# Projecting each expert's V three times stacked, and masking it out of PSUM

### Which function is being tuned?

```python
def _encoder_layer(x, iw, ib, ow, ob, l1w, l1b, l2w, l2b, n1w, n1b, n2w, n2b):
    b, s, d = x.shape                     # 16 images, 36 tokens, 256 features
    hd = d // H                           # 16 heads of 16
    qkv = x @ iw.T + ib
    q, k, v = jnp.split(qkv, 3, axis=-1)
    ...
    attn = jax.nn.softmax(scores, axis=-1)
    o = jnp.einsum('bhqk,bhkd->bhqd', attn, v).transpose(0, 2, 1, 3).reshape(b, s, d)
    o = o @ ow.T + ob
    x = _layernorm(x + o, n1w, n1b)
    ff = jax.nn.relu(x @ l1w.T + l1b) @ l2w.T + l2b
    return _layernorm(x + ff, n2w, n2b)
...
expert_outs = jax.vmap(_encoder_layer, in_axes=(None, 0, ...))(x, in_proj_w, ...)   # 4 experts
return jnp.einsum('be,ebsd->bsd', gate_weights * mask, expert_outs)
```

### Which lines change?

For every expert V is projected by two products of one image each, from `xt3` into both halves of the bank `a_bank[2]` (108 partitions), and `values` masks it from PSUM. The copy by ScalarE, the 18 transfers, their two tiles and semaphores go. The second half projection has a place of its own in TensorE's order. As V now takes the whole bank, base moves to the second half of `a_bank[0]`: both its products run after the gate's transpose, and TensorE waits for `base_ready` ahead of the transposes of expert 1's probabilities, which write that bank.

```diff
--- before.py
+++ after.py
@@ -272,9 +272,6 @@
...
-        v_tok = late_part(D)
-        v_copies = late_part(IMG, D, partitions=STACK * TOK)
-
         k_sb = late_part(HEADS, HD, partitions=P)
         v_sb = late_part(HD, HEADS, partitions=P)
         qt = sb("qt", [P, C, PADDED])
@@ -330,7 +327,6 @@
             sem(n) for n in ("gate_t_full", "gate_t_ready", "base_full", "base_ready"))
         first_k_full, first_k_copied = sem("first_k_full"), sem("first_k_copied")
         eqk_full, eqk_copied, ev_full, ev_ready = (sem(n) for n in ("eqk_full", "eqk_copied", "ev_full", "ev_ready"))
-        ev_copied, ev_dma = sem("ev_copied"), sem("ev_dma")
         eqk_t_full, q_ready, k_ready = sem("eqk_t_full"), sem("q_ready"), sem("k_ready")
         scores_full, scores_in, exp_ready, p_t_full, p_t_ready = (
             sem(n) for n in ("scores_full", "scores_in", "exp_ready", "p_t_full", "p_t_ready"))
@@ -417,13 +413,6 @@
             sp.wait_ge(sum_full, 4)
             sp.dma_start(res_rows.rearrange("p a b c -> p (a b c)"),
                          residuals.rearrange("a b c -> (a b c)").partition_broadcast(T)).then_inc(residual_dma, 16)
-            for e in range(1, EXPERTS):
-
-                sp.wait_ge(ev_copied, e)
-                sp.wait_ge(ev_ready, e)
-                for i in range(IMG):
-                    for s in range(STACK):
-                        sp.dma_start(v_copies[TOK * s:TOK * (s + 1), i], v_tok[toks_of[i]]).then_inc(ev_dma, 16)
             sp.wait_ge(acc_ready, EXPERTS)
             sp.dma_start(out, acc[:]).then_inc(out_dma, 16)
             sp.wait_ge(out_dma, 16)
@@ -762,20 +751,15 @@
                 wait_weight(f"e{e}_qkv")
                 project(qk_banks(e)[0][0:T, :], xt, f"e{e}_qkv", 3 * D, slice(0, 2 * D)).then_inc(eqk_full, 1)
 
-            def project_first_v(i):
-
-                pe.wait_ge(stacked, 1)
+            def project_v(e, i):
+
                 for k in range(C):
                     last = nc.tensor.matmul(a_bank[2][0:STACK * TOK, D * i:D * (i + 1)],
                                             xt3[:, IMG * k + i].rearrange("p s t -> p (s t)"),
-                                            weight("e0_qkv", k, 3 * D, slice(2 * D, 3 * D)),
+                                            weight(f"e{e}_qkv", k, 3 * D, slice(2 * D, 3 * D)),
                                             start=k == 0, stop=k == C - 1)
                 if i == IMG - 1:
                     last.then_inc(ev_full, 1)
-
-            def project_v(e):
-
-                project(a_bank[2][0:T, 0:D], xt, f"e{e}_qkv", 3 * D, slice(2 * D, 3 * D)).then_inc(ev_full, 1)
 
             def transpose_qk(e):
                 pe.wait_ge(eqk_copied, e + 1)
@@ -814,9 +798,6 @@
 
             def probs_values(e):
                 pe.wait_ge(ev_ready, e + 1)
-                if e == 1:
-
-                    pe.wait_ge(base_ready, 1)
                 for g, n in enumerate(STACKS):
                     if g in (0, 4):
                         pe.wait_ge(p_t_ready, 2 * e + g // 4 + 1)
@@ -887,11 +868,12 @@
                     if n + 2 < EXPERTS:
                         project_qk(n + 2)
                     else:
-                        project_v(n + 1)
+                        project_v(n + 1, 0)
                     project_out(n)
                     if n + 2 < EXPERTS:
-                        project_v(n + 1)
+                        project_v(n + 1, 0)
                     transpose_qk(n + 1)
+                    project_v(n + 1, 1)
                     down(e, 3, FB)
                     transpose_z1(n)
                     scores(n + 1)
@@ -918,9 +900,10 @@
             last.then_inc(logits_full, 1)
             pe.wait_ge(eqk_copied, 1)
             transpose_tokens(qk_banks(0)[1], qk).then_inc(eqk_t_full, 1)
-            project_first_v(0)
+            pe.wait_ge(stacked, 1)
+            project_v(0, 0)
             scores(0)
-            project_first_v(1)
+            project_v(0, 1)
 
             project_qk(1)
             transpose_probs(0)
@@ -929,17 +912,16 @@
             pe.wait_ge(gate_in, 1)
             transpose_qk(1)
             transpose_out(0)
-            project_v(1)
+            project_v(1, 0)
             project_out(0)
+            project_v(1, 1)
             project_qk(2)
             scores(1)
             transpose_z1(0)
 
 
-            pe.wait_ge(ev_copied, 1)
             pe.wait_ge(residual_ready, 5)
-            base = a_bank[2][0:T, 0:D]
-            nc.tensor.matmul(base, ident(tokens, T), h[:], start=True, stop=False)
+            base = a_bank[0][0:T, D:2 * D]
             for e in range(EXPERTS):
                 n = e + 1
                 up(e, 0)
@@ -953,7 +935,9 @@
                     if e == 0:
 
                         pe.wait_ge(gate_t_ready, 1)
-                        nc.tensor.matmul(base, gw_t[:], be2_rows[:], start=False, stop=True).then_inc(base_full, 1)
+                        nc.tensor.matmul(base, gw_t[:], be2_rows[:], start=True, stop=False)
+                        nc.tensor.matmul(base, ident(tokens, T), h[:], start=False, stop=True).then_inc(base_full, 1)
+                        pe.wait_ge(base_ready, 1)
                     transpose_probs(n)
                     transpose_up(e, 0)
                     transpose_up(e, 1)
@@ -1141,13 +1125,6 @@
                 act_e.wait_ge(eqk_t_full, 2 * e)
                 a.activation(qk[:], qk_banks(e)[0][0:T, :], ACT.Copy).then_inc(eqk_copied, 1)
 
-            def copy_v(e):
-                act_e.wait_ge(ev_full, e + 1)
-                if e > 1:
-
-                    act_e.wait_ge(ev_dma, 16 * IMG * STACK * (e - 1))
-                a.activation(v_tok, a_bank[2][0:T, 0:D], ACT.Copy).then_inc(ev_copied, 1)
-
             def up_copy(e, b):
                 act_e.wait_ge(eup_full, 2 * e + b + 1)
                 a.activation(ut[:, BANK * b:BANK * (b + 1)], up_banks(e)[0][b][0:T, :], ACT.Copy
@@ -1162,7 +1139,6 @@
             def finish_attention(n):
                 outputs_t(n)
                 if n + 1 < EXPERTS:
-                    copy_v(n + 1)
                     queries(n + 1)
                 if n + 2 < EXPERTS:
                     copy_qk(n + 2)
@@ -1180,7 +1156,6 @@
             act_e.wait_ge(scores_full, 2)
             queries(1)
             outputs_t(0)
-            copy_v(1)
             affine1(0)
             copy_qk(2)
             for e in range(EXPERTS):
@@ -1194,7 +1169,7 @@
                 up_copy(e, 1)
                 if e == 0:
                     act_e.wait_ge(base_full, 1)
-                    a.activation(acc[:], a_bank[2][0:T, 0:D], ACT.Copy).then_inc(base_ready, 1)
+                    a.activation(acc[:], a_bank[0][0:T, D:2 * D], ACT.Copy).then_inc(base_ready, 1)
                 if n < EXPERTS:
                     probs_t(n)
                 relus(e)
@@ -1409,15 +1384,11 @@
             def values(e):
 
                 m = STACK * TOK
-                if e == 0:
-                    dve.wait_ge(ev_full, 1)
-                    copies = a_bank[2][0:m, :].rearrange("p (i f) -> p i f", i=IMG)
-                else:
-                    dve.wait_ge(ev_dma, 16 * IMG * STACK * e)
+                dve.wait_ge(ev_full, e + 1)
+                if e:
 
                     dve.wait_ge(o_full, e)
-                    copies = v_copies
-                v.tensor_tensor(v_stack[:], copies,
+                v.tensor_tensor(v_stack[:], a_bank[2][0:m, :].rearrange("p (i f) -> p i f", i=IMG),
                                 kc[0:m, K_STACK:K_IMAGE].unsqueeze(1).to_broadcast([m, IMG, D]), ALU.mult
                                 ).then_inc(ev_ready, 1)
```

### What did one profiled run look like?

One profiled execution on the slowest core, in us unless ns is written; L12 is line 12 of the kernel. 1 busy time (PEld: TensorE's weight loads), 2 busy tenths in 40 slices (PEclk: granted clock), 3 DMA queues, 4 the chain that ended last, 5 costly groups with the idle time before them and its releaser, 6 DMA issues.

```text
span 150.8 us, 2130 instructions; the slowest of 8 cores (146.4 to 150.8 us)
## 1 busy us (share of the span) xinstructions
PE 133.8 (89%) x778; PEld 80.2 (53%) x778; DVE 72.4 (48%) x201; ACT 48.3 (32%) x126; POOL 32.8 (22%) x48
## 2 busy tenths in 40 slices
PE   5598897999899999896599897989999999999990
PEld 4254563536634665575378664434564565464350
DVE  0001653500574104498712667864467939945603
ACT  3001441352473341211220226245431832641320
POOL 8210200100100001246300490060014303501701
PEclk9999999999999999999956999999999999999998
DMA  4899999999999999999976000010001001000000
GB/s 114 157 289 337 323 348 328 341 342 341 337 289 294 347 335 356 341 299 349 339 168 147 26 0 0 14 49 0 0 0 52 11 2 49 10 0 4 0 0 20
DMA packets 7243, 25.47 MB, mean 169 GB/s; under 512 B 1317, under 2 KB 2425, under 8 KB 5881
## 3 DMA queue, kind: packets, MB, share of 16 engines
q1 hardware_dynamic: 6800, 25.11, 52.6%
q10 hardware_dynamic: 434, 0.24, 0.8%
HBM read 24.61 MB, written 0.07 MB: 164 GB/s over the span
## 4 chain that ended last, share of the span: by engine, by line
PE 59%; DVE 16%; issue 8%; DMA 6%; POOL 4%; SPq 3%; ACT 2%; POOLq 0%; DVEq 0%; ACTq 0%
PE f_bank L509 7%; PE a_bank L509 6%; PE a_bank L674 5%; PE f_bank L860 5%; DMA w<-in_weights 4%; PE f_bank L877 3%; PE a_bank L548 2%; SPq L426 2%; POOL rstd L438 2%; PE f_bank L526 2%; PE a_bank L630 2%; DMA w<-w 2%; PE a_bank L526 2%; PE s_bank L522 2%; PE s_bank L844 2%
## 5 line engine op out<-in xcount | busy, mean ns | idle before, releaser
L438 POOL TENSOR_TENSOR rstd<-var_eps,minus_half 72x1 f32<-72x1 f32 x14 | 8.1, 583 | 99.5 <-DVE var_eps L1220 93.9
L877 PE MATMUL f_bank<-w,hid 128*72 128x256 f32 x64 | 15.5, 382 | 0.0
L1218 DVE BATCH_NORM_STATS2 stats<-a_bank 72x6 f32<-72x256 f32 x4 | 1.7, 428 | 24.2 <-PE a_bank L674 8.4
L509 PE MATMUL a_bank<-w,xt 128*72 128x256 f32 (+1 forms) x40 | 12.8, 445 | 0.5 <-ACT xt L1026 0.5
L860 PE MATMUL f_bank<-w,x 128*72 128x512 f32 x24 | 11.0, 597 | 0.2 <-ACT x L1135 0.2
L509 PE MATMUL f_bank<-w,xt 128*72 128x512 f32 (+1 forms) x28 | 10.2, 505 | 0.9 <-DVE xt L1237 0.6
L877 PEld LDWEIGHTS f_bank<-w,hid 128*72 128x72 f32 x64 | 8.6, 143 | 3.8
L674 PE MATMUL a_bank<-w,scratch 128*72 128x256 f32 x36 | 8.3, 380 | 0.1
L509 PEld LDWEIGHTS a_bank<-w,xt 128*72 128x72 f32 x40 | 5.8, 153 | 4.4 <-issue 2.8
L548 PE MATMUL a_bank<-w,scratch 128*72 128x256 f32 x12 | 5.6, 640 | 2.6 <-DMA w<-in_weights 2.6
L993 ACT ACTIVATE z<-centred,rstd 72x128 f32<-72x128 f32 x5 | 2.0, 401 | 18.3 <-POOL rstd L438 18.3
(11 more groups left out here) (264 smaller groups left out, 260.3 us busy)
## 6 DMA issues: line engine op xcount, KB each, us to landing
w<-in_weights SPq DMA_DIRECT2D x10, 1024.0 KB, 25.2
w<-in_weights SPq DMA_DIRECT2D x6, 768.0 KB, 20.6
w<-in_weights SPq DMA_DIRECT2D x8, 512.0 KB, 16.8
w<-in_weights SPq DMA_DIRECT2D x12, 256.0 KB, 17.0
w<-in_residuals SPq DMA_DIRECT2D x1, 1440.0 KB
w<-w SPq DMA_DIRECT2D x18, 36.0 KB
kc<-in_constants SPq DMA_DIRECT2D x1, 279.0 KB, 7.6
scratch<-in_patches ACTq DMA_DIRECT2D x3, 72.0 KB, 6.1
```

The lines of the kernel that those rows point to most:

```text
L438: nc.gpsimd.tensor_tensor(rstd[:, n:n + 1], var_eps[:, n:n + 1], minus_half[:], ALU.pow).then_inc(rstd_ready, 1)
L509: last = nc.tensor.matmul(o, lhs[:, k], weight(name, k, n, cols), start=start and k == 0, stop=stop and k == kn - 1)
L877: product = nc.tensor.matmul(o, hid[:, k], weight(f"e{e}_down", k, D, slice(0, D)), start=k == 0 and not last, stop=k == FB - 1)
```

### How fast was the old version?

| what | value |
|---|---|
| time, median of 3 runs | 151.55 us (151.02 to 151.92) |
| span of the profiled execution, slowest core (it has no other time of its own) | 150.8 us |
| spans of the eight cores | 146.4 to 150.8 us |
| TensorE products, busy | 133.8 us (89%), x778 |
| VectorE, ScalarE, GpSimd, busy | 72.4, 48.3, 32.8 us |
| TensorE in the last 20 of the 40 slices of the span, busy tenths | 99897989999999999990 |
| chain that ended last, by engine | PE 59%, DVE 16%, issue 8%, DMA 6%, POOL 4%, SPq 3%, ACT 2% |
| granted TensorE clock, slowest core | 0.974 |

### What happened to the run time?

Slower: a run takes 2.5% more time than it did.

| | before | changed |
|---|---|---|
| time, median | 151.74 us (151.02 to 152.46, 4 runs) | 155.44 us (154.64 to 156.03, 4 runs) |
| ratio of the two, 95% interval | | 1.0249 (1.0183 to 1.0316) |
| profiled execution: its time, span of its slowest core | span 150.8 us | 155.03 us, 152.8 us |
| TensorE products | 133.8 us, x778 | 134.7 us, x790 |
| ScalarE | 48.3 us, x126 | 47.5 us, x123 |

The changed kernel is 3.7 us slower.

The account below looks back on a forecast made before the run. TensorE was taken to bound the stretch. Terms 0.58 + 0.75 + 0.85 + 0.44 + 0.45 = 3.1 us gave 154.6, lowered to 154.4 us for other waits; range 153.2 to 155.4 us.

Parts of the forecast that it names:

- almost wholly through TensorE: Encoder experts: the chain of waits runs almost wholly through TensorE, and the 18 transfers enter it once, for 0.19 us.
- the way to 150.6 us: Experts: transfers, their issue and copies cost 0.4 us TensorE idle for each of three, added products fill idle; faster 0.07.
- expert 1: second projection less the idle time ahead of the transposes of z: Expert 1: 0.94 us more TensorE work, less 0.36 us idle before the transposes of z, leaves 0.58 us.
- expert 2: second projection less the wait for the transfers: Expert 2: 0.94 us more TensorE work, less the 0.19 us that the transfers cost, 0.75 us.
- expert 3: second projection less some slack: Expert 3: 0.94 us more TensorE work, less some 0.1 of slack, 0.85 us.
- base: its product with h out of an idle place: Behind the gate's product: the product with h, moved from an idle place, adds 0.44 us, half a 0.88 us projection.
- base: TensorE's wait for ScalarE's copy: After base's products: TensorE waits for ScalarE's 0.38 us copy, with two handoffs about 0.45 us; transposes filled that time before.
- 0.94 us for the added projection: Experts 1 to 3: two half projections of 0.90 and 1.04 us replace one of 0.88, about 0.94 us more each.
- The credit for the transfers in expert 2: Expert 2: VectorE's masking waited 0.19 us for the transfers, taken off the added projection's 0.94 us.
- the last one: Whole kernel: forecast lowered from 154.6 to 154.4 us, since a little of the sum may fall into other waits.

### Why was the prediction too low?

**The way was right, and so was the main reason.** The prediction, 154.4 us with a range up to 155.4, held that TensorE sets the pace through the experts, that the added half projections lie on that path, and that the copies and transfers that go lay beside it. The changed kernel took 155.44 us. Each core's block of experts can be cut at the first product of probabilities with V of each expert. From expert 1 to 2 and from 2 to 3 TensorE was busy for 13.67 of 13.90 us and for 12.17 of 12.30 us in the kernel before, so there was no room for more. With the second half projection left out of the changed kernel, the time from expert 1 to 2 fell from 14.78 to 13.89 us and from 2 to 3 from 13.07 to 12.31 us, to 0.01 us what the kernel before takes. That is the main cause of the slowdown: three more projections of about 0.88 us on TensorE, half of the first in idle time, which cost 0.45 + 0.89 + 0.76 = 2.10 of the 3.22 us that a usual core lost. The rest is base, the residual that had to move to another bank: 0.68 us of waiting for its copy, and 0.44 us for its product with h. That product used to fill idle time ahead of the up projection; behind the change it adds to a full stretch. This 0.44 us is what is left once the half projection and the wait are both gone, so it was not switched off by itself.

**Not all of the path is TensorE.** The prediction had it run almost wholly through TensorE. On a usual core of the changed kernel 5.7 of the 14.78 us from expert 1 to 2 run through VectorE and ScalarE, from the end of the feed-forward products (113.2 us) to the masking of V that releases the next product with V (118.93 us), and TensorE waited for it by 0.22 us. The added half projection (110.14 us) stands ahead of the products that start this piece, so it moves the piece as a whole.

**The removed work gave back next to nothing.** A kernel that drops the copies and the 18 transfers, but adds no second projection and no wait, ran the later two stretches in 13.89 and 12.31 us, as with them. VectorE asks for V only after it has the sums of the exponentials, and by then the transfers for expert 2 had landed on the six of eight cores that took 13.89 us for that stretch before. So the way to 150.6 us that the prediction kept open, with the transfers and copies costing 0.4 us for each expert, has no ground in these two stretches; in the one from expert 0 to 1 no run takes them away by themselves.

**Terms of the sum against what the runs showed:**

| term | forecast, us | measured, us |
|---|---|---|
| expert 1: second projection less the idle time ahead of the transposes of z | 0.58 | 0.45 |
| expert 2: second projection less the wait for the transfers | 0.75 | 0.89 |
| expert 3: second projection less some slack | 0.85 | 0.76 |
| base: its product with h out of an idle place | 0.44 | 0.44 |
| base: TensorE's wait for ScalarE's copy | 0.45 | 0.68 |
| sum | 3.07 | 3.22 |

That the first three terms come so near in sum (2.18 against 2.10 us) is partly luck. Each was built on 0.94 us for the added projection, and that figure does not follow from its own rows: 0.90 + 1.04 us for two halves less 0.88 us for the one projection of before is 1.06. The halves took 0.86 and 0.90 us in the changed kernel, 0.88 us more than before. The errors of the terms, -0.13, +0.14 and -0.09 us, then nearly cancel.

**The mis-sized term is the wait for base, 0.45 us forecast and 0.68 measured.** It was priced as the copy of 0.38 us plus two handoffs. But a product whose result is waited for has to run to its end: its record is 0.65 us long, while the next product starts 0.49 us after it where TensorE does not wait. That part, 0.65 - 0.49 = 0.16 us, is hidden between products in a row and showed in front of this wait. The Trainium skill, in "TensorE: Matmul & The Clock Gate", section "Single matmul latency", puts the constant part of a single bf16 product at about 175 ns whatever its width; the 0.16 us here, in float32, is of the same order.

**The credit for the transfers in expert 2 was read from one core.** The 0.19 us of waiting for them stood in the trace of the slowest core, which took 14.05 us for that stretch; six others took 13.89 us. And that no other expert waits for them holds on that core alone: two others waited 0.24 and 0.20 us for those of expert 1.

**The other step that failed is the last one.** From a sum of 3.07 us over 151.55 us, which is 154.6, the forecast went down to 154.4, since "a little of it may fall into other waits". On a usual core no more fell into other waits than the terms already held: its stretches grew by 3.22 us. These two steps, 0.23 and 0.22 us, less the 0.08 us that the terms of the projections had too much, are the 0.37 us by which the forecast of 2.85 us fell short of a usual core's 3.22. On 151.55 us the 3.22 us give 154.8, inside the range; the measured median lies 0.04 us above the range, and the rest of the way to it is not explained by these terms.

**What the stretches do not hold.** The median time rose by 3.7 us, a usual core by 3.2. The remaining 0.5 us stays open. In the four executions of the result the slowest core of the changed kernel stood 1.6 us above the median core, no more than in 15 later executions of the kernel before. Those 15 have a median of 152.30 us, 0.56 us above the 151.74 us of the four that the result compares with, and against them the 155.44 us are 3.1 us more; so here the surplus may lie in the draw of the executions before, whose core spans are not on record. In a repeat beside those 15 the changed kernel took 156.23 us, 3.9 us more, with its slowest core 2.2 us above the median core. One thing that makes a core slow was seen: in the profiled execution of the changed kernel the slowest core had VectorE held for 1.76 us behind GpSimd, TensorE idle behind it for 1.27 us, and after that a granted clock of 0.50 for 3.4 us, 2.4 us in all. The same chain of events was seen in a kernel without the change, so it is not the change's alone. Whether it comes more often in the changed kernel is not settled: the mean granted clock of all cores was 0.976 in those 15 executions before, 0.978 and 0.977 in the four and four of the changed kernel, and 0.973 to 0.975 in the variants with one or both added costs taken out.

**Why base had to wait at all.** In its new place base takes columns 256 to 511 of its bank, and the transposes of expert 1's probabilities write columns 0 to 399 of the same bank. So they would overwrite a part of base, and it has to be out first. With base in a bank that TensorE wrote next only in the output projection of expert 1, the wait cost nothing and 0.68 us came back.

### What carries over to other kernels?

Where an engine is busy all through a stage, work that is moved onto it costs its full length (0.89 of 0.88 us from expert 1 to 2 here), and transfers that land before their reader asks are free: look first at when the reader asks, on more than one core. Price a wait on a TensorE result as the product's whole record plus the reader's time, not as the step to the next product. Before a buffer is widened over a bank, look at what lived in the rest of it: here the displaced base cost half as much as the widening itself (1.12 against 2.10 us).

### What did the runs show of the hardware that was not expected?

A VectorE instruction on 72 x 4 elements took 0.16 us (two tensors) or 0.23 us (a scalar operand) while GpSimd was idle, and up to 2.44 us when GpSimd's sum over 72 x 1024 elements ran; in the cases shown it ended 0.01 to 0.03 us after GpSimd's. That held for the form with a scalar operand (1.76 us, and 1.80 us for another such instruction) and for the one with two tensors (2.36 us). A maximum over 72 x 8 elements in the same time, 0.42 us after the sum had begun, took its 0.17 us and was not held. The Trainium skill, in "GPSIMD Engine Reference", section "Specifications", says that GpSimd shares its SBUF interfaces with VectorE and that they contend where a VectorE instruction has two SBUF inputs or runs in a 2-port mode. The form with two tensors has two SBUF inputs and agrees with that; whether the form with a scalar operand runs in such a mode no run here shows.

Behind such a hold, with TensorE busy for 1.75 of 3.5 us, the granted clock fell to 0.50 for 3.4 us and a projection of 0.86 us took 1.72. The hold kept TensorE idle for 1.27 us where it is idle for 0.57 on a usual core; these 0.7 us so became 2.4 us on that core. On another core, in the kernel without the second half projections, a hold of 1.82 us was followed by no fall and cost 0.77 us.
